# Zero rows behind each expert's last token: all row numbers loaded at once, the writes ahead of the wait for the scatters

## The chip, the core and the metric

The kernel runs on one core of one Trainium2 chip. The metric is the device time of one launch in microseconds (us); lower is better. The core's engines have their own instruction queues: TensorE (PE; PEld is its weight load), VectorE (DVE), ScalarE (ACT), GpSimd (POOL) and SyncE (SP). SP and ACT also issue plain DMAs, POOL issues the indirect ones.

## What is computed

Four residual blocks over 8192 tokens of 128 floats, each of the form `x = x + layernorm(f(layernorm(x)))`. The change lies in the fourth, a mixture of experts with 32 experts and one expert for each token:

```python
x = hidden_states.reshape(-1, h)
shared_out = _swiglu(x, shared_gate_w, shared_up_w, shared_down_w)
logits = x @ gate_w
topk_ids = jnp.argmax(logits, axis=-1)
topk_val = jnp.max(logits, axis=-1)
scores = jax.nn.sigmoid(topk_val)[:, None]
xs = x * scores
tokens_per_expert = jnp.zeros((E,), jnp.int32).at[topk_ids].add(1)
order = jnp.argsort(topk_ids)
sorted_x = xs[order]
g = _grouped_mm(sorted_x, routed_gate_w, tokens_per_expert)
u = _grouped_mm(sorted_x, routed_up_w, tokens_per_expert)
d = _grouped_mm(jax.nn.silu(g) * u, routed_down_w, tokens_per_expert)
inv = jnp.argsort(order)
routed_out = d[inv]
return (shared_out + routed_out).reshape(b, s, h)
```

## The kernel before

The program is written engine by engine and waits are written by hand. It runs six phases, each a block of its own that ends with a barrier of all five engines: means, mixing and tanh, attention, routing (`phase_route`, L801), experts (`phase_experts`, L1146), and the shared expert with the sum (`phase_shared_and_sum`, L1288).

**Routing** takes the tokens in 16 turns of 512. In each turn TensorE makes the logits, VectorE picks the expert and counts a place inside the expert's region, and GpSimd scatters the 4 x 128 scaled token rows with four indirect DMAs (L1094) to the DRAM tensor `expert_rows` (`rows`). Expert e's region begins at row e x ROOM; its tokens fill it from the front. A 33rd region at NE x ROOM serves as an empty tile.

Behind the last turn VectorE works out from the counts three tables in one row of SBUF, `tables` (32-bit integers, 289 cells): cells 0 to 127 the first row of every tile, cells 128 to 255 its expert, cells 256 to 288 (`2 * P` on) the 33 rows at which zeros must begin (for each expert the row behind its last token, `tail`, and the empty tile). L1071 is the last write of them and sets `tables_set`. VectorE then goes on to `result_rows` (L1075 to L1079), which only the last phase needs.

**The zero rows.** An expert's tokens rarely fill its last tile of 128, so 128 rows of zeros (`zeros`, 64 KB) are written behind each expert's last token. `write_tails` does it: SP does the first 17 of the 33 (cells 256 to 272), ACT the other 16 (cells 273 to 288). The row number is loaded from `tables` into a register of the queue's own sequencer (`load_values`, whose instruction stands at L76, TENSOR_LOAD), and a plain DMA with that register as its address follows (L894, L897). Each queue waits for the tables, then for all scatters (`scattered`, two semaphores), then loops: four row numbers with one load, four writes; SP has one more behind its loop. At the end each waits until its writes have landed (`tails_in`), and comes to the barrier, whose instructions have line L808. The rows that the zeros fill and the rows that the scatters fill are different rows.

**Experts** takes 95 tiles. SP loads each tile's first row from the same tables (L76) and then the tile `xs` (L1185, four loads in flight); TensorE transposes it (L1228) and multiplies it with the expert's weights (L1240 and on); TensorE's sequencer loads the expert numbers at L76 too, four cells for each turn outside the loop, seven for each pass of four turns in it. Nothing of this phase starts ahead of the barrier.

Of the kernel before, what the change touches and what calls it, by code (L numbers as in the profile page):

```python
# [20 lines left out]
P = 128  # L21
# [3 lines left out]
NU = B // UB  # L25
TILES = UB * J
# [47 lines left out]
def load_values(nc, engine, cells, largest):  # L74

    _, values = nc.values_load_multi_w_load_instructions(  # L76
        cells, engines=[engine], min_val=0, max_val=largest,
        skip_runtime_bounds_check_because="the tables are made on the chip from counts and clipped to their range")
    return values
# [714 lines left out]
NE = 32  # L794
TOKENS = B * T
ROOM = TOKENS + P
# [4 lines left out]
def phase_route(nc, io, x_sb, n_sb, ident, minus_half, passed, weights, onehots, ranks, rows, tables, bases, result_rows):  # L801
# [6 lines left out]
    with ctx:  # L808
        def sb(name, shape, dt=FP32):
            return ctx.enter_context(nc.sbuf_tensor(name, shape, dt))  # L810
# [4 lines left out]
        def sem(name):  # L815
            return ctx.enter_context(nc.semaphore(name))
# [11 lines left out]
        zeros = sb("zeros", [P, D])  # L828
# [45 lines left out]
        scattered = [sem("d_scat0"), sem("d_scat1")]  # L874
        step, end_done, tables_set = sem("d_step"), sem("d_end"), sem("d_tables")
        tails_in = [sem("d_tails0"), sem("d_tails1")]
# [6 lines left out]
        def write_tails(engine, half):  # L883


            engine.wait_ge(tables_set, 1)
            for p in range(2):
                engine.wait_ge(scattered[p], NU // 2 * TILES * 16)
            mine = (NE + 1 - half + 1) // 2
            name = mybir.EngineType.Activation if half else mybir.EngineType.SP  # L890
            first = half * (NE + 1 - mine) + 2 * P
            with engine.Fori(0, mine // 4, 1) as four:
                for start in load_values(nc, name, tables[0:1, bass.ds(four * 4 + first, 4)], NE * ROOM):
                    engine.dma_start(rows[bass.ds(start, P), :], zeros[:, :]).then_inc(tails_in[half], 16)  # L894
            for n in range(mine // 4 * 4, mine):
                start = load_values(nc, name, tables[0:1, first + n:first + n + 1], NE * ROOM)[0]
                engine.dma_start(rows[bass.ds(start, P), :], zeros[:, :]).then_inc(tails_in[half], 16)  # L897
            engine.wait_ge(tails_in[half], mine * 16)

        @block.sync  # L900
        def _(sp):
            sp.dma_start(wout[:, :], io["wout"]).then_inc(wout_in, 16)

            def turn(t, par, lo, hi):
                if lo == OUT:
                    wait(sp, z_done, t - 1)
                    sp.dma_start(yT[:, par, :], n_sb[:, unit_cols(t)]).then_inc(yT_in[par], 16)

                    few = bass.ds(t * EXPERTS_A_TURN, EXPERTS_A_TURN)
                    sp.dma_start(w13[:, few, 0, :], io["routed_gate"][few].rearrange("e h i -> h e i")).then_inc(weights_in, 16)  # L910
                    sp.dma_start(w13[:, few, 1, :], io["routed_up"][few].rearrange("e h i -> h e i")).then_inc(weights_in, 16)
                    for i in range(2):
                        sp.dma_start(w2[:, few, i, :], io["routed_down"][few, i * P:(i + 1) * P, :].rearrange("e i h -> i e h")).then_inc(weights_in, 16)
            turns(sp, turn, NU, SKEW)
            for p in range(2):
                sp.wait_ge(n4T_kept[p], NU // 2 * 16)
            write_tails(sp, 0)
# [181 lines left out]
        def _(act):  # L1099
# [4 lines left out]
            def turn(t, par, lo, hi):  # L1104
# [26 lines left out]
                if lo <= CHOOSE <= hi:  # L1131
# [9 lines left out]
                    last.then_inc(scaled_done, 1)  # L1141
            turns(act, turn, NU, SKEW)
            write_tails(act, 1)


# [359 lines left out]
```

## Time and profile before

| | us |
|---|---|
| median of 3 runs (lowest, highest) | 1131.03 (1127.68, 1132.33) |
| time of the profiled execution | 1127.52 |
| its span, first to last instruction | 1125.8 |
| routing phase's barrier opens | 815.5 |
| experts' first matmul | 817.87 |
| shared phase begins | 1003.8 |

All starts are microseconds from the start of the span. The profile's page sums over the span; what the change touches is one stretch of 26 us near 800, so it is read from the timeline, the waits and the windows of that stretch. SP and ACT show little busy time there: issuing DMAs and loading registers are not counted as busy, and stand as rows of the engines' queues (SPq, ACTq).

### The profile page before, as it was taken

What the parts mean: (1) busy time and instruction counts of PE and PEld (TensorE: products, weight loads), DVE (VectorE), ACT (ScalarE), POOL (GpSimd) and SP (SyncE); (2) the same over time, 40 slices, a digit from 0 to 9 for tenths busy, and PEclk for the clock granted to TensorE, in tenths of its full rate; (3) what the DMA queues carried; (4) which work ended last, traced back from release to release, by engine and by line L of the source; (5) the groups of instructions that cost most, each with busy time, mean ns of one, the idle gap of its engine ahead of it and who ended that gap; (6) DMA issues with size and microseconds to landing.
All of it is one profiled execution on the core that took longest, in us unless ns stands there. A gap on an engine that the chain in (4) does not pass through costs nothing. (4 is left out here: it accounts for less than half of the span.)

```text
span 1125.8 us, 25121 instructions
## 1 busy us (share of the span) xinstructions
PE 848.1 (75%) x6840; PEld 565.8 (50%) x6841; DVE 737.3 (65%) x2258; ACT 538.2 (48%) x1113; POOL 661.7 (59%) x767
## 2 busy tenths in 40 slices
PE   5466776357999999999996555654089999988884
PEld 1144554234666666666664345553055555554443
DVE  5337888633888888888886357776434444437775
ACT  5514555302677777677675246655044444431110
POOL 6357777753888888888885237777200000028885
PEclk8768887555999999999998656555589999999998
DMA  5000000024677677777775466542322222212222
GB/s 158 12 19 1 1 0 0 0 83 150 227 255 262 239 261 241 258 242 251 251 239 178 127 190 202 180 133 76 96 80 68 72 69 67 69 45 70 76 76 65
DMA packets 127403, 143.23 MB, mean 127 GB/s; under 512 B 12929, under 2 KB 79874, under 8 KB 127362
## 3 DMA queue, kind: packets, MB, share of 16 engines
q1 hardware_dynamic: 104114, 122.19, 33.3%
q10 hardware_dynamic: 19152, 12.17, 3.5%
q0 software_dynamic: 4096, 8.40, 2.6%
q8 instruction: 17, 0.28, 0.1%
q14 instruction: 24, 0.20, 0.1%
HBM read 79.79 MB, written 50.33 MB: 116 GB/s over the span
## 5 line engine op out<-in xcount | busy, mean ns | idle before, releaser
L714 DVE TENSOR_TENSOR prod<-s_ps,second_sb 128x1024 f32<-128x1024 f32 x192 | 232.8, 1220 | 31.0 <-PE yT_ps L671 18.6
L778 ACT COPY second_sb<-s_ps 128x1024 f32<-128x1024 f32 x192 | 194.4, 1012 | 95.0 <-PE s_ps L652 91.1
L1417 POOL DMA_INDIRECT f_routed<-expert_results,f_place_at x64 | 70.0, 1093 | 225.4 <-DVE f_place_at L1373 208.1
L752 POOL TENSOR_SCALAR_AFFINE_SELECT prod<-prod 128x512 f32<-128x512 f32 (+1 forms) x192 | 151.8, 791 | 68.9 <-DVE prod L714 66.0
L627 PE MATMUL job_ps<-n_sb,wproj 128*128 (+1 forms) x512 | 158.7, 436 | 16.5 <-DVE rot_parts L706 11.8
L652 PE MATMUL s_ps<-queries,keys 32*128 32x256 f32 (+1 forms) x2048 | 111.0, 312 | 19.4 <-ACT second_sb L778 12.8
L706 DVE TENSOR_TENSOR rot_parts<-job_ps,rot_table 128x512 f32<-128x512 f32 x128 | 88.2, 689 | 54.7 <-PE job_ps L627 49.6
L627 PEld LDWEIGHTS job_ps<-n_sb,wproj 128*128 128x128 f32 x512 | 94.2, 205 | 49.9 <-DVE rot_parts L706 21.1
L652 PEld LDWEIGHTS s_ps<-queries,keys 32*128 32x128 f32 x2048 | 76.6, 190 | 70.9 <-ACT second_sb L778 42.6
L1258 DVE TENSOR_TENSOR hid<-gu_ps,silu 128x256 f32<-128x256 f32 x95 | 40.4, 425 | 101.9 <-ACT silu L1282 101.9
L671 PE MATMUL yT_ps<-prod,vpad 128*32 128x256 f32 (+1 forms) x2048 | 101.2, 340 | 1.1 <-POOL prod L752 1.1
L1240 PE MATMUL gu_ps<-w,xsT 128*128 x190 | 99.4, 605 | 0.0
L731 POOL TENSOR_TENSOR rot<-rot_parts 128x512 f32<-128x512 f32 x64 | 82.0, 1282 | 14.9 <-DVE rot_parts L706 14.9
L1221 PEld LDWEIGHTS res_ps<-w,hidT 128*128 128x128 f32 x380 | 50.2, 190 | 76.0 <-issue 76.0
L736 POOL TENSOR_TENSOR split<-rot,split 128x512 fp32r<-128x512 f32 x64 | 81.7, 1276 | 3.9 <-ACT split L765 3.9
L1094 POOL DMA_INDIRECT expert_rows<-scaled,place_at x64 | 65.7, 1027 | 24.9 <-issue 21.9
L671 PEld LDWEIGHTS yT_ps<-prod,vpad 128*32 128x32 f32 x2048 | 59.3, 113 | 32.2 <-issue 3.6
L1221 PE MATMUL res_ps<-w,hidT 128*128 x380 | 62.5, 287 | 15.1 <-issue 13.4
L1282 ACT ACTIVATE silu<-gu_ps 128x256 f32<-128x256 f32 x95 | 36.5, 385 | 66.2 <-PE gu_ps L1240 66.2
L956 PE MATMUL logits_ps<-gate,n4T 128*128 128x32 f32 x128 | 29.4, 393 | 47.4 <-ACT n4T L1128 47.4
L469 DVE TENSOR_SCALAR n<-x_sb,b_plain_moments,b_plain_rstd 128x128 f32<-128x128 f32 (+1 forms) x128 | 48.6, 446 | 21.3 <-POOL b_plain_rstd L275 21.3
L1432 ACT ACTIVATE f_silu<-f_g 128x512 f32<-128x512 f32 x32 | 19.1, 597 | 88.6 <-PE f_g L1342 88.6
(179 smaller groups left out, 1591.3 us busy)
## 6 DMA issues: line engine op xcount, KB each, us to landing
split_parts<-split SPq DMA_DIRECT2D x64, 512.0 KB, 3.6
queries<-split_parts SPq DMA_DIRECT2D x96, 256.0 KB, 3.4
keys<-split_parts SPq DMA_DIRECT2D x96, 256.0 KB, 4.3
xs<-expert_rows SPq DMA_DIRECT2D x95, 64.0 KB, 1.8
expert_results<-res ACTq DMA_DIRECT2D x95, 64.0 KB, 1.6
x_sb<-in_L_attn_x SPq DMA_DIRECT2D x16, 256.0 KB, 2.8
xT<-n_sb SPq DMA_DIRECT2D x32, 128.0 KB, 4.8
yT<-n_sb SPq DMA_DIRECT2D x16, 256.0 KB, 2.6
```

Source lines behind the costliest of these rows:

```text
L627: last = pe.matmul(job_ps[:, s, :], lhsT=wproj[:, j, s, :], rhs=n_sb[:, bass.ds(t * T, T)], start=True, stop=True)
L652: last = pe.matmul(dst[:, i, c * width:(c + 1) * width], lhsT=keys[par][strip, g, kind, first:first + P], rhs=queries[par][strip, g, kind, ...
L671: last = pe.matmul(yT_ps[s * STRIP:(s + 1) * STRIP, 0, j * P:T], lhsT=vpad[par][:, head:head + STRIP], rhs=weighted, start=(m == 0 and j = ...
L706: dve.tensor_tensor(parts[:, qk, kind, :, :], job_ps[:, :, :], table[:, :, :], ALU.mult).then_inc(job_out, 1)
L714: dve.tensor_tensor(prod[:, pair, piece, :, :], s1_ps[k % 2][:, :, :], second[:, k % 2, :, :], ALU.mult).then_inc(prod_done, 1)
L731: pool.tensor_tensor(rot[:, qk, :, :], parts[:, qk, :, 0, :], parts[:, qk, :, 1, :], ALU.add).then_inc(rot_done, 1)
L736: pool.tensor_tensor(split[:, qk, 1, :, :], rot[:, qk, :, :], split[:, qk, 0, :, :].bitcast(FP32), ALU.subtract).then_inc(rest_done, 1)
L752: pool.affine_select(tile, tile, pattern=[[0, 2 * PIECE // width], [1, P]], compare_op=ALU.is_ge, fill=0.0, base=0, channel_multiplier=-1) ...
L778: act.copy(second[:, k % 2, :, :], s2_ps[:, :, :]).then_inc(second_out, 1)
L1221: last = pe.matmul(res_ps[par][:, :], lhsT=hidT[:, par, i * P:(i + 1) * P], rhs=w2[:, :, :, :].rearrange("p e i f -> p (e i f)")[:, bass.d ...
L1240: pe.matmul(gu_ps[q][:, :, :].rearrange("p g i -> p (g i)"), lhsT=xsT[:, q, :], rhs=w13[:, :, :, :].rearrange("p e g i -> p (e g i)")[:, b ...
L1417: pool.indirect_dma_start(out=routed[:, par, k * D:(k + 1) * D], out_offset=None, in_=results[:, :], in_offset=bass.IndirectOffsetOnAxis(a ...
```

## The change

In `write_tails` the wait for the scatters moves from ahead of the writes to behind them, ahead of the wait for the writes' landing. The loop is gone: each queue loads all its row numbers with one load (17 on SP from cell 256, 16 on ACT from cell 273) and issues its writes in straight code.

```diff
--- before.py
+++ after.py
@@ -884,17 +884,13 @@
 
 
             engine.wait_ge(tables_set, 1)
-            for p in range(2):
-                engine.wait_ge(scattered[p], NU // 2 * TILES * 16)
             mine = (NE + 1 - half + 1) // 2
             name = mybir.EngineType.Activation if half else mybir.EngineType.SP
             first = half * (NE + 1 - mine) + 2 * P
-            with engine.Fori(0, mine // 4, 1) as four:
-                for start in load_values(nc, name, tables[0:1, bass.ds(four * 4 + first, 4)], NE * ROOM):
-                    engine.dma_start(rows[bass.ds(start, P), :], zeros[:, :]).then_inc(tails_in[half], 16)
-            for n in range(mine // 4 * 4, mine):
-                start = load_values(nc, name, tables[0:1, first + n:first + n + 1], NE * ROOM)[0]
+            for start in load_values(nc, name, tables[0:1, first:first + mine], NE * ROOM):
                 engine.dma_start(rows[bass.ds(start, P), :], zeros[:, :]).then_inc(tails_in[half], 16)
+            for p in range(2):
+                engine.wait_ge(scattered[p], NU // 2 * TILES * 16)
             engine.wait_ge(tails_in[half], mine * 16)
 
         @block.sync
```

SP's queue in `write_tails`, as built. The names are the destination and source of the instruction, ISA is the address arithmetic of the write behind it, and within the loop (L892) three more pairs of L894 follow the one shown. Before:

```order
L892 UNCONDITIONAL_BRANCH
L892 ISA
L76 TENSOR_LOAD tables
L894 ISA
L894 DMA expert_rows<-zeros 128x128
...
L892 REGISTER_ALU
L892 COMPARE_AND_BRANCH
L76 TENSOR_LOAD tables
L897 ISA
L897 DMA expert_rows<-zeros 128x128
L808 UNCONDITIONAL_BRANCH
```

Now, with the waits shown (line numbers of the changed kernel; L891 is the write, and fifteen more pairs stand where lines are left out):

```order
L76 TENSOR_LOAD tables [waits d_tables,d_kept1,d_kept0]
L891 ISA
L891 DMA expert_rows<-zeros 128x128
L891 ISA
L891 DMA expert_rows<-zeros 128x128
...
L808 UNCONDITIONAL_BRANCH [waits d_tails0,d_scat1,d_scat0]
```

Five loads became one, the loop's arithmetic and branches are gone, and the wait for the scatters (`d_scat0`, `d_scat1`) stands with the wait for the writes' landing ahead of the barrier. ACT's queue is changed alike, with four loads before and one now, and 16 writes.

## Rows read from the trace of the kernel before

**Rows 1.** The page: the span in 40 slices, busy tenths.

```profile
PE   5466776357999999999996555654089999988884
...
PEclk8768887555999999999998656555589999999998
```

**Rows 2.** Timeline, 789 to 826 us: start, length, engine, line, operation, count.

```profile
795.98 0.41 DVE L1071 CAST tables<-end_ps 1x256 int32<-1x256 f32 x1
...
796.80 1.02 POOL L1094 DMA_INDIRECT expert_rows<-scaled,place_at  x1 [0.30 <-issue]
...
800.46 11.18 SPq L894 DMA_DIRECT2D expert_rows<-zeros  x16
...
800.96 12.96 ACTq L894 DMA_DIRECT2D expert_rows<-zeros  x16
...
802.34 0.20 DVE L1079 CAST result_rows<-result_row 128x64 uint32<-128x64 f32 x1
...
816.03 1.93 SPq L1185 DMA_DIRECT2D xs<-expert_rows  x4
...
817.87 0.44 PE L1228 MATMUL xsT_ps<-ident,xs 128*128 128x128 f32 x1 [22.12 <-DMA xs<-expert_rows]
```

**Rows 3.** SyncE's queue, 790 to 821 us: L888's wait instructions; a wait (total, times, longest).

```profile
L888 SPq EVENT_SEMAPHORE  x2: 28/1210/2393, 794.0 to 799.1; - x2
...
SPq L888 <- DMA expert_rows<-scaled,place_at: 2.7, 1, 2.7
```

**Rows 4.** Instructions of L808, the barrier behind the routing phase (ns min/median/max, start).

```profile
L808 POOLq DRAIN  x1: 11370/11370/11370, 791.7 to 791.7; - x1
...
L808 ACTq COMPARE_BRANCH  x1: 37/37/37, 815.1 to 815.1; - x1
...
L808 SPq EVENT_SEMAPHORE  x1: 17/17/17, 815.5 to 815.5; - x1
```

**Rows 5.** Loads of table values into registers, L76 (ns, start us), single and together.

```profile
L76 SPq TENSOR_LOAD <-tables x1: 521/521/521, 799.7 to 799.7; - x1
...
L76 SPq TENSOR_LOAD <-tables x1: 297/297/297, 854.1 to 854.1; - x1
...
L76 SPq TENSOR_LOAD <-tables x1: 284/284/284, 811.8 to 811.8; - x1
...
L76 SPq TENSOR_LOAD <-tables x1: 676/676/676, 982.4 to 982.4; - x1
...
L76 PEldq TENSOR_LOAD <-tables x1: 344/344/344, 822.7 to 822.7; - x1
...
L76 PEldq TENSOR_LOAD <-tables x1: 1004/1004/1004, 820.8 to 820.8; - x1
...
L76 PEldq TENSOR_LOAD <-tables x1: 1057/1057/1057, 853.5 to 853.5; - x1
...
L76 ACTq TENSOR_LOAD <-tables x4: 927/1086/1337, 799.4 to 810.5; - x4
```

**Rows 6.** The zero writes, L894: four on a queue, one issue, and landing.

```profile
803.61 1.89 SPq L894 DMA_DIRECT2D expert_rows<-zeros  x4
...
800.96 1.98 ACTq L894 DMA_DIRECT2D expert_rows<-zeros  x4
...
L894 SPq DMA_DIRECT2D expert_rows<-zeros x16: 332/333/380, 800.5 to 811.3; - x16
...
L894 ACTq DMA_DIRECT2D expert_rows<-zeros x16: 339/351/391, 801.0 to 813.6; - x16
...
DMA to landing us min/median/max: 1.5/1.6/2.1
```

**Rows 7.** Windows: busy us of each engine, clock, DMA share, GB/s.

```profile
802.50:803.00 0.50, 0.00 (x0) 0.00 (x0) 0.03 (x1) 0.00 (x0) 0.00 (x0) 0.50 0.94 257
...
820.00:825.00 5.00, 4.84 (x16) 2.08 (x15) 1.42 (x4) 2.82 (x7) 0.00 (x0) 0.76 0.30 91
```

**Rows 8.** Landing of the transfers of L907, earlier in the same phase.

```profile
DMA to landing us min/median/max: 2.3/2.6/6.1
```

## The prediction

> **What bounds the kernel now.** The page's slices [rows 1] show engines busy nearly everywhere and one hole, the 29th slice (788 to 816 us): TensorE's digit there is 0 and its clock 5. The change sits in that hole, so the timeline of it comes next [rows 2]: the tables are written by 796.39 (L1071 at 795.98, 0.41 long); GpSimd makes its last scatter's descriptors until 797.82; the zero writes begin at 800.46 on SP and 800.96 on ACT; VectorE is done at 802.54; the first tile is fetched at 816.03 and TensorE starts at 817.87. From 802.54 on no compute engine works: the stretch is bounded by two queues that issue 33 small writes. Then SP's waits [rows 3]: its first wait ended with the tables (794.0 + 2.39 = 796.4), the next one, for the scatters, took 2.7 us more, to 799.1. Last the barrier [rows 4]: ACT's own wait is over at 815.1 and the barrier opens at 815.5; SP had issued its first 16 writes by 811.64, ACT by 813.92 [rows 2], and GpSimd's drain ended at 791.7 + 11.37 = 803.1. So ACT's writes end the phase, and everything behind it, tile fetch first, hangs on that point.
>
> **The wait that moves.** Both queues now start at 796.4 instead of 799.1: 2.7 us at each head. The scatters still land near 799.1, long before the writes do, so the wait behind them costs nothing while the writes take over 3 us. Zeros and scatters write different rows, so no order between them is needed.
>
> **The loads.** Before, ACT made four of 1.09 us (median) and SP five of 0.28 to 0.52; now each makes one, with 16 or 17 values. No row shows so long a load. What sets its price can be read from the short ones [rows 5]. On SP one cell takes 0.284, three take 0.676: 0.196 for each further cell. Four cells that begin at a multiple of four take 0.297, about one read. TensorE's sequencer shows the same: turn 4 loads cells 128 to 131 in 0.344, turn 3 cells 127 to 130 in 1.004. (Its other rows fit: 21 loop passes near 1.06, two more fours at 0.34.) ACT always begins at cell 273 + 4n, never at a multiple of four, hence its 0.93 to 1.34. I read this as: an aligned four counts as one read, other cells cost one each, at 0.20 us on SP and 0.25 on ACT (1.086 less 0.1, over four).
>
> SP's 17 cells from 256 are four aligned fours and one cell, 5 reads: 0.09 + 5 x 0.20 = 1.1 us. ACT's 16 from 273 are three cells, three aligned fours (276 to 287) and cell 288, 7 reads: 0.1 + 7 x 0.25 = 1.85 us. That holds if the fours are found inside a load that begins off a boundary. If they aren't, ACT makes 16 reads, 0.1 + 16 x 0.25 = 4.1 us; that end is a rival below. The low end is a single aligned read, 0.3.
>
> **The issues.** In the old code four writes in a row on SP span 1.89, so (1.89 - 0.33) / 3 = 0.52 from one to the next; on ACT (1.98 - 0.38) / 3 = 0.53, while both queues issued at once [rows 6]. These steps stay. What goes is what the loops put between the fours: from one four to the next SP took (11.18 - 1.89) / 3 = 3.10 and ACT (12.96 - 1.98) / 3 = 3.66, against 2.1 straight [rows 2].
>
> **The sum.** SP: 796.4 + 1.1 = 797.5; the first write 0.25 later (as 800.22 to 800.46), 797.8; the 17th 16 x 0.52 = 8.3 later, 806.1; landed at 807.7. ACT: 796.4 + 1.85 = 798.25; the first write 0.4 later (before, 1.56 from the load's start to it, with a load of 1.1), 798.65; the 16th 15 x 0.53 = 7.95 later, 806.6; landed with 1.6 at 808.2. Landing reached 2.1 when both queues issued together [rows 6], so I add 0.2: 808.4. ACT is still last. The barrier moves from 815.1 to 808.4, 6.7 us earlier, and the fetch, the first matmul and the rest with it. GpSimd at 803.1 and VectorE at 802.54 are next late, 5 us inside. The profiled execution took 1127.52, so 1120.8; it stood at the low end of the runs shown (median 1131.03, 3.5 higher). Taking 6.7 from the median gives **1124.3 us**.
>
> **Do 33 writes fit?** They are 33 x 65,536 bytes = 2.16 MB. Where the old bursts overlapped, the DMA engines moved 257 GB/s at a share of 0.94 [rows 7], so 8.4 us of moving is the floor, and two queues at 0.52 ask for 250 GB/s. Moving from about 798.4 on ends at 806.8 plus the acknowledgement, which is inside the sum above, with no room beside it.
>
> **Rival 1: the unaligned load is read cell by cell.** ACT's load takes 4.1 us instead of 1.85. First write at 800.9, last at 808.9, landed at 810.5: the gain is 4.6 to 4.7 us, 1126.3. For it: every ACT load of before costs four reads. Against: TensorE's seven cells from an aligned start (at 853.5) take 1.057, as one four and three cells, so loads are at least partly taken by fours; nothing shows one that reaches a boundary midway. The Trainium skill, "Runtime: NRT & Kernel Launch", section "Instruction fetch mechanics", puts such a load at some 200 ns a register even in bulk. By its figure ACT's would take an estimated 3.2 us, which is this rival; the trace agrees for single cells (0.196) and not for aligned fours (0.297 for all four).
>
> **Rival 2: the queues hinder each other.** Now both issue without a pause for 8 us. If an issue on one had to wait for the other's, 33 x 0.35 = 11.6 us would follow 797.8, landed at 811.0: a gain of 4.1, 1126.9. If landing stretched as in the same phase beside other traffic, 6.1 instead of 1.6 [rows 8], the gain is 2.2, 1128.8. Against: both queues kept 0.52 to 0.53 while they issued together, and an ACT issue took 0.34 at best and 0.39 at worst, an SP issue 0.33 to 0.38 [rows 6]. The Trainium skill, "Perfetto Trace Analysis", section "DMA Instruction — HWDGE (DVE, Sync)", says that the generator is locked for exclusive use during an issue. The trace shows a lengthening of 0.05 us and no full wait, since two steps of 0.53 side by side leave only 0.265 for each issue of 0.34.
>
> **Rival 3: nothing moves.** The barrier would have to be held by another engine. GpSimd's drain ends 5.3 us behind its last descriptor work; if the zero writes now ran ahead of the last scatters and pushed it, it would have to slip from 803.1 to 815 to eat it all. 1131.
>
> **Rival 4, slower: the clock stays low in the experts phase.** TensorE's granted clock stands at its low level through the hole (digit 5 [rows 1]) and averages 0.76 from 820 to 825 us [rows 7], then 1.00: it rises some 4.5 us behind the first matmul. The change starts this phase earlier after a shorter pause, so the rise may fall elsewhere. Each microsecond of matmul work at half clock costs one more, and TensorE is over 95% busy there. From 12.4 us more at half clock (6.7 + 5.7) the kernel would be slower by 0.5%; 16 us would give 1133.6. Against: 4.84 busy of 5 us is what it sees as soon as the phase runs, and nothing in that changes.
>
> **How the numbers follow.** Forecast (a gain of 5.7 to 8) 0.53; rival 1 0.25; rival 2 0.14; rival 3 0.04; rival 4 0.04. A measurement of this kernel tells about 0.5%, 5.7 us, from no change, and runs of one kernel differed by 4.6. Of the forecast's chance some four fifths read as faster, of rival 1's, whose gain of 4.7 is just short, a third: 0.51 faster. Slower is rival 4 and a little noise, 0.05; the rest, 0.44, is no change. The range: 1119.5 (a gain of 8 off the profiled execution's time) to 1129.0 (rival 2's stretched landing off the median), which holds the forecast and rivals 1 and 2.
>
> **What would show it.** SP's and ACT's L76 begin at 796.4 to 796.5; SP's takes near 1.1 and ACT's near 1.9 (rival 1: near 4); 17 and 16 writes lie 0.52 to 0.53 apart (rival 2: 0.6 and more); ACT passes its landing wait at 808.4; the first transpose comes at 811.2, and the experts and shared phases keep their lengths (186 and 122 us). I am wrong if ACT's load is long, if steps widen together, or if the time gained at the barrier comes back in the experts phase.

## The result and the profile after

| | before | changed |
|---|---|---|
| median of 4 runs, us | 1130.45 | 1123.39 |
| lowest, highest | 1127.68, 1132.33 | 1122.35, 1124.99 |
| span of the profiled execution | 1125.8 | 1123.2 |

The ratio is 0.9942 with a 95% interval of 0.9922 to 0.9962: 4.3 to 8.8 us less. A second set of 12 runs (e1 below) gave 0.9960 (0.9945 to 0.9975), 4.5 us.

The timeline of the changed kernel (start, length, engine, line, operation, count), against [rows 2]:

```profile
797.09 0.41 DVE L1067 CAST tables<-end_ps 1x256 int32<-1x256 f32 x1
...
797.90 1.03 POOL L1090 DMA_INDIRECT expert_rows<-scaled,place_at  x1 [0.31 <-issue]
...
799.72 8.96 SPq L891 DMA_DIRECT2D expert_rows<-zeros  x17
...
801.73 8.51 ACTq L891 DMA_DIRECT2D expert_rows<-zeros  x16
...
803.44 0.19 DVE L1075 CAST result_rows<-result_row 128x64 uint32<-128x64 f32 x1
...
812.45 1.94 SPq L1181 DMA_DIRECT2D xs<-expert_rows  x4
...
814.47 0.45 PE L1224 MATMUL xsT_ps<-ident,xs 128*128 128x128 f32 x1 [17.61 <-DMA xs<-expert_rows]
```

The tables are written at 797.50 (797.09 + 0.41), 1.1 us later than before; everything ahead of them is untouched, and that much differs from one execution to the next. So times are counted from the tables from here on. Both queues begin to load at once, and the writes run in one piece: 17 on SP in 8.96 us, 16 on ACT in 8.51. But ACT's first write comes 4.2 us behind the tables. The loads (ns, start), against [rows 5]:

```profile
L76 SPq TENSOR_LOAD <-tables x1: 1560/1560/1560, 797.6 to 797.6; - x1
...
L76 ACTq TENSOR_LOAD <-tables x1: 4032/4032/4032, 797.5 to 797.5; - x1
```

ACT's one load of 16 row numbers takes 4.03 us, SP's of 17 takes 1.56. The issues and landings, against [rows 6]:

```profile
L891 SPq DMA_DIRECT2D expert_rows<-zeros x17: 332/332/654, 799.7 to 808.4; - x17
...
L891 ACTq DMA_DIRECT2D expert_rows<-zeros x16: 338/360/436, 801.7 to 809.9; - x16
...
DMA to landing us min/median/max: 1.5/1.8/2.2
```

From one write to the next ACT took (8.51 - 0.36) / 15 = 0.54, SP (8.96 - 0.33) / 16 = 0.54: next to no crowding. The barrier, against [rows 4]:

```profile
L808 POOLq DRAIN  x1: 11365/11365/11365, 792.9 to 792.9; - x1
...
L808 DVEq COMPARE_BRANCH  x1: 47/47/47, 803.7 to 803.7; - x1
...
L808 SPq COMPARE_BRANCH  x1: 41/41/41, 810.1 to 810.1; - x1
...
L808 ACTq COMPARE_BRANCH  x1: 43/43/43, 811.5 to 811.5; - x1
...
L808 SPq EVENT_SEMAPHORE  x1: 17/17/17, 811.9 to 811.9; - x1
```

ACT's wait ends last, at 811.5; the barrier opens at 811.9, 14.4 us behind the tables. Before it was 815.5 - 796.4 = 19.1. **The barrier gained 4.7 us.** GpSimd (792.9 + 11.4 = 804.3) and VectorE (803.7) had been ready for 7 us or more.

The experts phase, barrier to barrier, took 189.3 us (before 188.3), the last phase 122.0 (before 122.0).

### The profile page after: what moved, and what is told of

Its sections match the earlier page's. It is cut to its first block and busy times, and to the rows that moved or that the text cites. A ratio compares the mean times of both kernels' runs of the same rounds, so it can differ in the third digit from the quotient of the medians.

```text
span 1123.2 us, 25087 instructions
## 1 busy us (share of the span) xinstructions
PE 853.6 (76%) x6840; PEld 568.7 (51%) x6841; DVE 736.9 (66%) x2258; ACT 538.2 (48%) x1112; POOL 661.1 (59%) x767
## 5 line engine op out<-in xcount | busy, mean ns | idle before, releaser
L652 PE MATMUL s_ps<-queries,keys 32*128 32x256 f32 (+1 forms) x2048 | 111.2, 313 | 19.1 <-ACT second_sb L778 12.5
L1428 ACT ACTIVATE f_silu<-f_g 128x512 f32<-128x512 f32 x32 | 19.1, 597 | 88.8 <-PE f_g L1338 88.8
```

The source lines that it names most:

```text
L652: last = pe.matmul(dst[:, i, c * width:(c + 1) * width], lhsT=keys[par][strip, g, kind, first:first + P], rhs=queries[par][strip, g, kind, ...
```

## Experiments

All times "behind the tables" are from the end of the last write of `tables` to the barrier's opening, both in the profile of the run. The barrier's opening is the start of SP's EVENT_SEMAPHORE of line L808. The row of before has the trace shown above and the 29 runs taken beside e1 to e4. e6 and e7 have one run each, so their traces are read and not their times.

| kernel | ACT's loads, us | behind the tables | median us (runs) | ratio to before (interval) |
|---|---|---|---|---|
| before | 4 x 1.09 | 19.1 | 1129.31 (29) | 1 |
| e1, changed kernel again | 3.84 | 14.2 | 1124.80 (12) | 0.9960 (0.9945 to 0.9975) |
| e2, order only | 4 x 1.00 | 16.0 | 1127.26 (12) | 0.9975 (0.9960 to 0.9989) |
| e3, straight only | 3.84 | 17.0 | 1128.52 (12) | 0.9992 (0.9979 to 1.0006) |
| e4, split 16 and 17 | 1.47 | 12.3 | 1121.62 (6) | 0.9933 (0.9913 to 0.9952) |
| e5, e4 with an early table | 1.60 | 6.5 | 1116.12 (5) | 0.9878 (0.9858 to 0.9897) |
| e6, cells moved up by one | 3.75 | 14.8 | 1124.99 (1) | |
| e7, ACT's load cut in three | 2.15 in sum | 13.2 | 1122.99 (1) | |

Runs of before beside e5 to e7: median 1129.51 (9).

### e1: the changed kernel again

Expected:

> The changed kernel once more, to size the whole. In its first profile the barrier opened 14.4 us behind the tables (811.9 against 797.5), before 19.1 (815.5 against 796.4): 4.7 less, which is rival 1 (ACT's one load took 4.03 us). The timed runs said 7.1 us between the medians, ratio 0.9942. Theory A (the gain is what the barrier shows, the rest is spread between runs): ratio near 0.9955 to 0.9965, 4 to 5 us. Theory B (something more than the barrier was gained, 6.7 us as forecast): ratio near 0.9940 again.

Measured: ratio 0.9960, 4.5 us. Its tables, its barrier and the clock window (busy us of PE, PEld, DVE, ACT, POOL; granted clock; DMA share; GB/s):

```profile
798.74 0.40 DVE L1067 CAST tables<-end_ps 1x256 int32<-1x256 f32 x1
...
L808 SPq EVENT_SEMAPHORE  x1: 17/17/17, 813.3 to 813.3; - x1
...
820.00:821.00 1.00, 1.00 (x6) 0.53 (x5) 0.21 (x1) 0.19 (x1) 0.00 (x0) 0.92 0.19 57
```

799.14 to 813.3 is 14.2 us, as good as the first trace's 14.4. Theory A holds: the gain is the barrier's, 4.7 to 4.9 us in the traces and 4.5 in the runs. The first four runs' 7.1 us between the medians was high by what runs spread (before: 1127.17 to 1134.0).

### e2: only the order

Against the kernel before.

```diff
 engine.wait_ge(tables_set, 1)
-for p in range(2):
-    engine.wait_ge(scattered[p], NU // 2 * TILES * 16)
 mine = (NE + 1 - half + 1) // 2
...
+for p in range(2):
+    engine.wait_ge(scattered[p], NU // 2 * TILES * 16)
 engine.wait_ge(tails_in[half], mine * 16)
```

> The loop with its loads by four stays; only the wait for the scatters goes behind the writes. Theory A (the time is in the queues' heads and in what stands between the writes, each to be added up): the loops start 2.7 us earlier and keep their length, so the barrier opens 16.4 us behind the tables (19.1 before), a gain of 2.7, ratio near 0.9976. Theory B (early writes and the last scatters share the DMA engines and hinder each other): the writes' steps widen from 0.53 in the first three microseconds, and the gain is under 1.5.

```profile
795.76 0.41 DVE L1071 CAST tables<-end_ps 1x256 int32<-1x256 f32 x1
...
797.67 11.45 SPq L892 DMA_DIRECT2D expert_rows<-zeros  x16
...
797.97 12.57 ACTq L892 DMA_DIRECT2D expert_rows<-zeros  x16
...
L76 ACTq TENSOR_LOAD <-tables x4: 947/1000/1139, 796.4 to 807.4; - x4
...
L808 SPq EVENT_SEMAPHORE  x1: 17/17/17, 812.2 to 812.2; - x1
```

Measured: 16.0 us behind the tables (796.17 to 812.2), 3.1 less than before; the runs give 2.8 by the ratio and 2.0 between the medians. ACT's first four writes, those beside the last scatters, take 1.90 us (1.98 before [rows 6]): they weren't slower. Theory A; the moved wait is worth the 2.7 that SP's wait for the scatters was [rows 3]. The other 0.4 is ACT's loads: 4.09 us in sum against 4.44, and its 16 writes with the loop take 12.57 us against 12.96.

### e3: only the straight code

Against the changed kernel: the wait goes back ahead of the writes.

```diff
 engine.wait_ge(tables_set, 1)
+for p in range(2):
+    engine.wait_ge(scattered[p], NU // 2 * TILES * 16)
 mine = (NE + 1 - half + 1) // 2
...
-for p in range(2):
-    engine.wait_ge(scattered[p], NU // 2 * TILES * 16)
 engine.wait_ge(tails_in[half], mine * 16)
```

> One load and straight code as in the change, but the wait for the scatters stays ahead. ACT's load of 16 cells from 273 again near 4.0 us. Theory A: 799.1 + 4.0 + 0.4 + 15 x 0.54 + 1.6 = 813.2 where the old loop came to 815.1, so 17.1 behind the tables, a gain of 1.9, ratio near 0.9983; with e2's 2.7 it adds up to the change's 4.7. Theory B (the forecast's load of 1.85): a gain of 4.0, ratio near 0.9965.

```profile
800.38 0.41 DVE L1067 CAST tables<-end_ps 1x256 int32<-1x256 f32 x1
...
807.60 8.61 ACTq L893 DMA_DIRECT2D expert_rows<-zeros  x16
...
L76 ACTq TENSOR_LOAD <-tables x1: 3841/3841/3841, 803.6 to 803.6; - x1
...
L808 SPq EVENT_SEMAPHORE  x1: 17/17/17, 817.8 to 817.8; - x1
```

Measured: 17.0 us behind the tables (800.79 to 817.8), 2.1 less than before. The runs say 0.8, with an interval that holds both no change and 2.1, so this part is shown by the trace alone. ACT's load is long here too, so neither the early start nor the scatters make it so. e2's 3.1 and e3's 2.1 add up to 5.2, the whole showed 4.7 to 4.9. On ACT the four loads of before took 4.44 us in sum and the one load takes 3.84, so only 0.6 of the 2.1 us is the loads'; the rest is what the loop put between the writes.

### e4: where ACT's cells begin

Against the changed kernel.

```diff
-mine = (NE + 1 - half + 1) // 2
+mine = NE // 2 + half
 name = mybir.EngineType.Activation if half else mybir.EngineType.SP
-first = half * (NE + 1 - mine) + 2 * P
+first = half * (NE // 2) + 2 * P
```

> The changed kernel with the 33 cells split 16 to SP and 17 to ACT, so that ACT's load begins at cell 272, a multiple of four. Theory A (a load is read by fours where its first cell stands at a multiple of four, and cell by cell otherwise): ACT's load falls from 4.03 us to 1.4 to 1.6, ACT has one write more (0.54), and its landing wait ends 1.9 to 2.1 us sooner: the barrier opens 12.3 to 12.6 us behind the tables. Ratio to the kernel before near 0.994. Theory B (ACT loads simply take 0.25 us a value, aligned or not): the load takes 4.3 us and the barrier is 0.8 later than in the change, 15.2 behind the tables.

```profile
797.19 0.41 DVE L1067 CAST tables<-end_ps 1x256 int32<-1x256 f32 x1
...
799.26 9.04 ACTq L891 DMA_DIRECT2D expert_rows<-zeros  x17
...
L76 ACTq TENSOR_LOAD <-tables x1: 1466/1466/1466, 797.6 to 797.6; - x1
...
L76 SPq TENSOR_LOAD <-tables x1: 1326/1326/1326, 797.7 to 797.7; - x1
...
L808 ACTq COMPARE_BRANCH  x1: 42/42/42, 809.6 to 809.6; - x1
...
L808 SPq EVENT_SEMAPHORE  x1: 17/17/17, 809.9 to 809.9; - x1
```

Measured: ACT loads 17 cells from 272 in 1.47 us, where 16 cells from 273 took 3.84 to 4.03. The barrier opens 12.3 us behind the tables, 2 us sooner than in the change although ACT has one write more, and the kernel is 7.7 us faster than before. Theory B (0.25 us a value) had 4.3 us and is out. ACT's wait for its writes ends 12.0 us behind the tables (797.60 to 809.6), where the forecast for the change stood: once the load is short, the rest of the forecast's sum comes out.

### e6: the same on SP

The change, with `first` one higher, the table one cell longer and its two writes moved by one cell.

```diff
-first = half * (NE + 1 - mine) + 2 * P
+first = half * (NE + 1 - mine) + 2 * P + 1
```

> The changed kernel with the zero-row cells moved up by one in the table: SP loads 17 cells from 257, ACT 16 from 274. Theory A (the first cell's place decides): SP's load grows from 1.56 us to 17 x 0.20 to 0.24 = 3.4 to 4.2, ACT's stays near 3.9 to 4.0; SP then ends last with its 17 writes, the barrier opens 14.3 to 15 us behind the tables. Theory B (SP is the faster reader, ACT the slower, whatever the place): SP stays near 1.5, ACT near 4.0, the barrier as in the change, 14.3.

```profile
798.18 0.40 DVE L1067 CAST tables<-end_ps 1x256 int32<-1x256 f32 x1
...
L76 SPq TENSOR_LOAD <-tables x1: 3937/3937/3937, 798.7 to 798.7; - x1
...
L76 ACTq TENSOR_LOAD <-tables x1: 3751/3751/3751, 798.6 to 798.6; - x1
...
L808 SPq COMPARE_BRANCH  x1: 38/38/38, 813.1 to 813.1; - x1
...
L808 SPq EVENT_SEMAPHORE  x1: 17/17/17, 813.4 to 813.4; - x1
```

Measured: SP's load of 17 cells goes from 1.56 to 3.94 us (0.23 a cell) because it begins at 257. It isn't the queue that is slow. SP's wait now ends last, at 813.1, and the barrier opens 14.8 us behind the tables (798.58 to 813.4), as Theory A had it. Both loads (257 to 273 and 274 to 289) contain three complete groups of four; neither load took less than 0.23 us a cell, so none of the groups was read together.

### e7: ACT's load cut by hand

Against the changed kernel.

```diff
-for start in load_values(nc, name, tables[0:1, first:first + mine], NE * ROOM):
+cuts = [(0, 3), (3, 15), (15, 16)] if half else [(0, mine)]
+starts = []
+for lo, hi in cuts:
+    starts.extend(load_values(nc, name, tables[0:1, first + lo:first + hi], NE * ROOM))
+for start in starts:
```

> The changed kernel, but ACT loads its 16 cells with three loads cut at the boundaries of four: 273 to 275, 276 to 287, 288; then the 16 writes. Theory A (fours are read together when the load's first cell stands at a multiple of four): 0.75 + 1.1 + 0.3 = 2.1 to 2.3 us for the three against 3.9, and the barrier 1.6 us sooner, 12.7 behind the tables. If the fours of one load can't be taken beyond the first, the middle load alone takes near 2.5 and the three 3.6.

```profile
797.09 0.40 DVE L1071 CAST tables<-end_ps 1x256 int32<-1x256 f32 x1
...
799.74 9.09 SPq L895 DMA_DIRECT2D expert_rows<-zeros  x17
...
799.90 8.96 ACTq L895 DMA_DIRECT2D expert_rows<-zeros  x16
...
L76 ACTq TENSOR_LOAD <-tables x1: 971/971/971, 797.5 to 797.5; - x1
...
L76 ACTq TENSOR_LOAD <-tables x3: 379/802/971, 797.5 to 799.4; - x3
...
L808 ACTq COMPARE_BRANCH  x1: 42/42/42, 810.4 to 810.4; - x1
...
...
L808 SPq EVENT_SEMAPHORE  x1: 17/17/17, 810.7 to 810.7; - x1
```

Measured: the same 16 cells in 0.97 (273 to 275), 0.80 (276 to 287) and 0.38 (288), 2.15 us in sum. The middle load brings twelve cells in less than the first brings three. The barrier opens 13.2 us behind the tables (797.49 to 810.7), 1.2 sooner than the change, not the 1.6 expected. ACT's first write came 1.8 us sooner (799.90, against 801.73 in the change), but its 16 writes took 8.96 us instead of 8.51, one issue among them 0.84 us, and its wait ended only 1.1 us sooner, at 810.4 (SP's at 810.2). What held that one issue isn't shown; in e4, where both queues begin together too, 17 writes took 9.04. An estimate from the 253 GB/s that the changed kernel moved with both queues busy (806 to 808, shown below): 33 writes of 64 KB are 8.5 us of moving. With a landing of 1.6 that ends at 809.4 in e4 (from 799.26) and at 809.8 in e7 (from 799.74), 0.2 and 0.6 us before ACT's wait ended. By this estimate quicker loads or issues have little left to gain; no run tried it.

### e5: the zero rows' cells written early

On e4. The cells need only the counts, so they are written right behind them and get a semaphore of their own.

```diff
-engine.wait_ge(tables_set, 1)
+engine.wait_ge(tails_set, 1)
...
 link(dve.tensor_copy(count[:, :], rank_ps[:, 0, :]))
+dve.memset(tables[0:1, 2 * P + NE:2 * P + NE + 1], NE * ROOM)
+dve.tensor_tensor(tables[0:1, 2 * P:2 * P + NE], count[0:1, :], region[0:1, :], ALU.add).then_inc(tails_set, 1)
...
-dve.tensor_tensor(tail[:, :], count[:, :], region[:, :], ALU.add)
...
-dve.memset(tables[0:1, 2 * P + NE:2 * P + NE + 1], NE * ROOM)
-dve.tensor_copy(tables[0:1, 2 * P:2 * P + NE], tail[0:1, :])
```

> e4's split, and the 33 zero-row cells are written to the table as soon as the counts stand (three operations behind the counts, near 791 where the other tables come at 797), with a semaphore of their own; the writes start then, beside the last four or five scatters. Theory A (the barrier is held by the writes until something else is later; GpSimd's drain ends 6.7 us and VectorE 6.3 us behind the tables, VectorE some 0.2 more here): the writes have landed some 12 us behind their start, near 803.5 where the tables come at 797.5, and the barrier opens 6.9 to 7.6 us behind the tables, where e4 opened 12.3: 5 us more gain, ratio near 0.989. Theory B (writes and scatters hinder each other on the DMA engines): the steps widen beyond 0.6 or GpSimd's drain slips, and the barrier opens 9 us or more behind the tables.

```profile
790.06 0.17 DVE L1048 TENSOR_TENSOR tables<-count,region 1x32 int32<-1x32 f32 x1
...
792.04 9.15 ACTq L891 DMA_DIRECT2D expert_rows<-zeros  x17
...
796.36 0.41 DVE L1066 CAST tables<-end_ps 1x256 int32<-1x256 f32 x1 [0.75 <-PE end_ps L960]
...
L808 POOLq DRAIN  x1: 10265/10265/10265, 792.0 to 792.0; - x1
...
L808 ACTq COMPARE_BRANCH  x1: 43/43/43, 802.7 to 802.7; - x1
...
L808 DVEq COMPARE_BRANCH  x1: 47/47/47, 803.0 to 803.0; - x1
...
L808 SPq EVENT_SEMAPHORE  x1: 17/17/17, 803.3 to 803.3; - x1
...
DMA to landing us min/median/max: 1.8/2.2/2.7
...
798.00:800.00 2.00, 0.00 (x0) 0.00 (x0) 1.90 (x4) 0.00 (x0) 0.00 (x0) 0.50 1.06 279
```

Measured: the writes start at 792.04, beside the last four scatters, and the barrier opens 6.5 us behind the other tables (796.77 to 803.3), a little under the 6.9 to 7.6 expected. GpSimd's drain ends 5.5 us behind the tables, where it was 6.7 before: in every other trace one of the last scatters takes 1.99 us, here all of them take 0.96. Why isn't known. Now three engines come together: GpSimd's drain ends at 802.3, ACT's wait at 802.7, VectorE at 803.0. VectorE is last, so more speed in the writes would bring nothing. With 279 GB/s moved and a DMA share of 1.06 in the view (798 to 800), as good as full, the landings grow to 2.2 us (median) and GpSimd's scatters are not slowed. This is the best version: 13.4 us under the median of before beside it.

## Why the prediction was right in its numbers and wrong in its likeliest case

The time, 1123.39 us, lies near the forecast of 1124.3 and in the range, and the sign is right. The case that came is **rival 1**, not the forecast. The barrier gained 4.7, where the forecast had 6.7 and rival 1 4.6 to 4.7. Counted from the tables, ACT's landing wait ended 14.0 us behind them (797.5 to 811.5); the forecast had 12.0 (796.4 to 808.4), rival 1 14.1 (810.5). That the median of the first runs fell near the forecast is luck, the spread of four runs; twelve more gave 4.5 us.

- **The wait that moves**: right. 2.7 forecast, 3.1 measured alone (e2), and the scatters cost nothing behind the writes.
- **ACT's load**: the step that failed. 1.85 us from seven reads was wrong, 4.03 and 3.84 measured. The prediction named the open point, whether fours are found inside a load that begins off a boundary, and took the wrong side. They are not (e4, e6, e7). What the Trainium skill states ("Runtime: NRT & Kernel Launch", section "Instruction fetch mechanics": some 200 ns a register, even in bulk) is near the 0.24 us a cell of these loads; for loads from an aligned cell the runs show 0.09 (1.56 over 17). The rest of the sum was sound: in e4, where ACT's load took 1.47, its wait ended 12.0 behind the tables.
- **SP's load**: 1.1 forecast, 1.56 measured. Fours were read together, as forecast, but the price was too low. It was taken from loads of 0.28 to 0.30 [rows 5]; SP's own four loads of an aligned four in this stretch took 0.52 (the first, [rows 5]), 0.35, 0.41 and 0.42 before. From e7's 0.38 for one cell and 0.80 for twelve each further four comes to 0.21, what a further cell was taken for; from SP's 0.52 for a first four, 16 cells in 1.33 (e4) make it 0.27. How the missing 0.46 splits between a dearer start and dearer fours isn't shown. SP wasn't last, so it cost nothing.
- **The issues**: 0.52 and 0.53 forecast, 0.54 measured, with both queues busy for 8 us. Rival 2 did not come: the DMA engines moved 253 GB/s at a share of 0.93 from 806 to 808, and the landings' median went from 1.6 to 1.8, the 0.2 that the forecast had added.
- **The first write behind the load**: on ACT 0.4 forecast, 0.2 measured (801.5 to 801.73); on SP 0.25 forecast, 0.5 to 0.6 measured (799.16 to 799.72). SP's costs nothing for the same reason as its load.
- **What is late next**: right, so rival 3 did not come. GpSimd and VectorE came 6.8 and 6.2 us behind the tables and became the limit only in e5.
- **Rival 4**: in the small. Its figure was wrong in itself: by its own rule 16 us more, on top of 1124.3, is 1140.3 and not 1133.6. The clock windows of the changed kernel (806 to 808, and the rise):

```profile
806.00:808.00 2.00, 0.00 (x0) 0.00 (x0) 0.00 (x0) 0.00 (x0) 0.00 (x0) 0.50 0.93 253
...
820.00:821.00 1.00, 1.00 (x5) 0.81 (x4) 0.51 (x2) 0.54 (x2) 0.00 (x0) 0.52 0.00 0
```

The one of before, where it rises:

```profile
822.00:823.00 1.00, 1.00 (x4) 0.33 (x3) 0.40 (x1) 0.10 (x1) 0.00 (x0) 0.80 0.17 50
```

A mean of 0.52 over 820 to 821 puts the rise at 820.96, 6.5 us behind the first matmul (814.47). Before, 0.80 over 822 to 823 puts it at 822.4, 4.5 us behind (817.87). In e1 it was 4.4, in e2 7.2, in e4 6.0; the experts phase took 188.3 us before, 189.3 changed, 188.2 in e1, 189.5 in e2, 188.8 in e4. Over all nine traces the phase is about 0.4 us longer for each microsecond that the rise comes later. So the late rise gives back up to 1 us. But it changes between executions of the same kernel (6.5 and 4.4 in two traces of the changed one), so it can't be put down to the change. That is why the span shrank by 2.6 only: 4.7 at the barrier, less 1.1 us that the tables came later, less 1.0 in the experts phase.

## What to carry to other kernels

When row numbers or addresses are loaded from a table into registers, start each load at a cell whose number is a multiple of four: here 16 or 17 cells cost 1.3 to 1.6 us so and 3.8 to 4.0 otherwise, and an uneven split in two halves (17 and 16) hides the fault in one queue. Ask of each wait what its data need: the zero rows needed neither the scatters nor the other tables, and writing their cells some 6 us earlier moved the barrier by 5.8 us more (12.3 in e4, 6.5 in e5), more than the whole change did (4.7). Where the change is no larger than what the runs differ by, count from an event in the trace that lies just ahead of it, so that the spread of the earlier phases drops out.

## What the hardware showed that was not expected

- A register load is read by fours when its first cell's number is a multiple of four, and cell by cell when it isn't, even where whole groups of four lie inside it. In e7 three cells from 273 took 0.97 us and the twelve from 276 took 0.80; 16 cells from 273, which contain those twelve, took 3.84 to 4.03, 0.24 to 0.25 us each. Shown on SP (e6) and on ACT (e4, e7).
- The granted clock of TensorE rose 4.4 to 7.2 us behind the first matmul of the experts phase in kernels that do the same there, and the phase took 188.2 to 189.5 us with it. What sets the moment was not tried.
- Two queues that issue 64 KB writes without a pause fill the DMA engines (253 GB/s at a share of 0.93 in the changed kernel), and yet an issue took 0.33 to 0.36 us in the median and the landing 1.8.
